# Two instruction orders rewritten in a two-layer attention pipeline: an exponential ahead of two copies on ScalarE, and a reciprocal, a transposition and a normalisation moved on VectorE

## The chip, the core and the metric

One core of one Trainium2 chip runs the whole program. The metric is the device time of one execution in microseconds (us); lower is better. The engines work side by side, each through its own queue in program order: TensorE (PE; its weight loads are shown as PEld), VectorE (DVE), ScalarE (ACT), GpSimd (POOL) and SyncE (SP, which here only issues DMAs). Queues meet at semaphores: an instruction that waits holds everything behind it on its own engine.

## What is computed

Four blocks follow each other on x, 32 batches of 128 tokens by 128 features in float32. The last two run together in the stage that the change touches:

```python
# L2, "wide": 16 heads of 64, pre-norm, keys and values from the context (96 features)
h = _layernorm(x, gamma, beta)
Q = (h @ Wq).reshape(B, NQ, 16, 64); K = (context @ Wk)...; V = (context @ Wv)...
attn = softmax(einsum('bihd,bjhd->bhij', Q, K), axis=-1) * scale
x = x + einsum('bhij,bjhd->bihd', attn, V).reshape(B, NQ, 1024) @ Wo + bo
# L3, "narrow": 16 heads of 8, no norm
q, k, v = x @ Wq.T, context @ Wk.T, context @ Wv.T      # split into 16 heads of 8
x = softmax(q @ k.T * 8 ** -0.5) @ v, heads joined, @ Wo.T + bo + x
```

## The kernel before, in words

`wide_and_narrow` is a software pipeline written out by hand. Each engine has a function `step(t)` that is called for t from -4 to 34, and each call does a part of several batches: `w_...(t.plus(1))` is the part of the wide layer for batch t+1, `n_...(t.plus(-2))` a part of the narrow layer for batch t-2. Steps 5 to 26 are a hardware loop whose body is two steps (an odd t and then an even t); the others are written out once each. Steps 32 and later run `tail_step`.

Scores of a batch are computed in two halves of 8 heads, called slots. For the wide layer:

- **Slot 0.** VectorE takes the row maxima (`w_row_maxima(.,0)`, L1727) and negates them (`w_negate_maxima`, L1738: 8 numbers a row, SBUF to SBUF). ScalarE computes the exponentials with the negated maximum as bias and the row sums as a by-product (`w_exponentiate_0`, L1571, in two parts r = 0 and r = 1 of 4 heads each). VectorE takes reciprocals of the sums (`w_invert(.,0)`, L1774), GpSimd multiplies them in (`w_divide`, L1947, 1024 numbers a row), VectorE transposes in 32x32 squares (`w_turn_squares`, L1794), and SP sends the result through DRAM and back.
- **Slot 1.** VectorE subtracts the row maxima itself (`w_subtract_maxima`, L1748), ScalarE exponentiates (`w_exponentiate_1`, L1588), VectorE sums (`w_add_up`, L1759) and takes reciprocals (`w_invert(.,1)`, also L1774); then GpSimd divides and VectorE transposes, as above.

All other results of TensorE go through a ring of 4 PSUM banks, filled in a fixed order, of which the part that matters is

```python
order = [("w.PV0", -1, "act"), ("w.PV1", -1, "act"), ("w.q0", 2, "act"), ("w.k0", 2, "act"),
         ("n.T0", -3, "act"), ("n.T1", -3, "act"), ("w.Wo", -1, "dve"), ("n.T2", -3, "act"), ...
```

The name is followed by the lag of the batch and by the engine that empties the bank. A fill waits (`start_fill`) until the fill four places ahead of it has been emptied: `n.T0` waits for `w.PV0`, `n.T1` for `w.PV1`, `w.Wo` (the output projection of the wide layer, L1483) for `w.q0`, `n.T2` for `w.k0`. ScalarE empties `w.q0` and `w.k0` in `w_projections(.,0)` (copies into `w_qT` and `w_kT`, L1560, a helper's line that many copies share). `n.T0` and `n.T1` exist from step 3 on, and `w.q0` up to step 29.

TensorE's order in a step is: wide scores (L1371), `w.PV0`, `w.PV1` (L1443), `w.q0`, `w.k0` (L1405), `n.T0`, `n.T1` (L1398), `w.Wo` (L1483), narrow scores (`n_score`, L1388, which wait for both parts of `w_exponentiate_0`), `n.T2`, `n.T3`, the narrow layer's weighing `n.PV` (L1456), and projections and values up to `n.v` (L1433, which waits for `n_finish` on VectorE, L1823) and `w.hT` (L1470).

GpSimd's order in a step is: `w_divide(t, 1)`, which waits for `w_invert(t, 1)`; a small copy; `w_divide(t+1, 0)`; `w_add_bias`; `n_copy_rows` (which waits for `w_finish` on VectorE, L1817, and on which the transposition `n.hT` on TensorE, L1475, waits); `n_add_bias` (which waits for `n_finish`); the layer norm's deviation; `n_set_keys_apart` (L1939); `w_stage_context` (L1929).

`w_normalise` (L1722) is a subtraction and multiplication with two numbers of each row, 128 numbers a row, SBUF to SBUF.

Of the kernel before, what the change touches and what calls it, by code (L numbers as in the profile page):

```python
# [1205 lines left out]
def wide_and_narrow(nc, W, N, x, ctxT, ident, minus_half, eps, head_mask, waits, store):  # L1206
# [26 lines left out]
    def here(at, lag):  # L1233
        return 0 <= at.n + lag < BATCHES

    with ExitStack() as ctx:
# [78 lines left out]
        def bank(name, at):  # L1315
            return ring_banks[:, ring.bank(name, at), :]

        def await_filled(engine, name, at):
            engine.wait_ge(filled[ring.engine[name]], ring.count(name, at))
# [7 lines left out]
        def w_slot(at, s):  # L1327
            return w_probs[:, at.n % 2, s, :, :]
# [227 lines left out]
        def _(act):  # L1556
            nc.scalar.activation(table_loader[:, :], eps[:, :], ACT.Exp)

            def copied(to, src):
                nc.scalar.activation(to, src, ACT.Copy).then_inc(emptied["act"], 1)  # L1560

            def w_exponentiate_0(at, r):
                if r == 0:
                    act.wait_ge(w_neg_max_ready, at.times(1, 1))
                    if at.n >= 1:
                        act.wait_ge(w_inverted[0], at.times(1, 0))
                    if at.n >= 2:
                        act.wait_ge(w_squares_turned, at.times(2, -3))
                for i in range(GROUP):
                    h = GROUP * r + i  # L1570
                    done = nc.scalar.activation(w_slot(at, 0)[:, h, :], scores[:, 0, r, i, :], ACT.Exp, scale=W.scale,  # L1571
                                                bias=w_neg_max[:, h:h + 1], accum_out=w_sums[:, r, 0, i:i + 1])
                done.then_inc(w_exp_ready[0], 1)
# [20 lines left out]
            def w_projections(at, n):  # L1594
                for name, to in ((f"w.q{n}", w_qT), (f"w.k{n}", w_kT)):
                    await_filled(act, name, at)
                    copied(to[:, at.n % 2, 4 * n:4 * n + 4, :].rearrange("p c t -> p (c t)"), bank(name, at))
# [5 lines left out]
            def w_weighted(at, s):  # L1603
                await_filled(act, f"w.PV{s}", at)
                copied(w_oT[:, GROUP * s:GROUP * (s + 1), :].rearrange("p c t -> p (c t)"), bank(f"w.PV{s}", at))
# [52 lines left out]
            def step(t):  # L1658
                if t.n >= BATCHES:
                    tail_step(t)  # L1660
                    return
                if here(t, 1):
                    w_exponentiate_0(t.plus(1), 0)
                if here(t, -1):
                    w_weighted(t.plus(-1), 0)
                    w_weighted(t.plus(-1), 1)
                if here(t, 2):
                    w_projections(t.plus(2), 0)
                if here(t, 1):
                    w_exponentiate_0(t.plus(1), 1)  # L1670
                if here(t, -3):
                    n_turned_probs(t.plus(-3), 0)
                    n_turned_probs(t.plus(-3), 1)
                if here(t, 1):
                    w_exponentiate_1(t.plus(1))
                if here(t, -3):
                    n_turned_probs(t.plus(-3), 2)
                    n_turned_probs(t.plus(-3), 3)
                    n_turned_inverses(t.plus(-3))
                if here(t, -2):  # L1680
                    n_exponentiate_0(t.plus(-2), 0)
                if here(t, -1):
                    n_turned_h(t.plus(-1))
                if here(t, 2):
                    w_projections(t.plus(2), 1)
                if here(t, -2):
                    n_exponentiate_0(t.plus(-2), 1)
                if here(t, -1):
                    n_projections(t.plus(-1))
                if here(t, -2):  # L1690
                    n_exponentiate_1(t.plus(-2))
                if here(t, 1):
                    w_values(t.plus(1), 0)
                    w_values(t.plus(1), 1)
                if here(t, -2):
                    n_values(t.plus(-2))

            steps(act, step)

        @block.vector  # L1700
        def _(dve):
# [7 lines left out]
            def w_statistics(at):  # L1709
                p = at.n % 2  # L1710
                nc.vector.bn_stats(stats[:, p, :], x[:, at.index, :]).then_inc(stats_ready, 1)
                dve.wait_ge(stats_ready, at.times(1, 1))
                nc.vector.memset(wait_carrier[:, :], 0.0)
                nc.vector.bn_aggr(moments[:, p, :], stats[:, p, :]).then_inc(moments_ready, 1)
# [42 lines left out]
            def w_add_up(at):  # L1757
                dve.wait_ge(w_exp_ready[1], at.times(1, 1))
                nc.vector.tensor_reduce(w_sums[:, :, 1, :], w_slot(at, 1).rearrange("p (r i) k -> p r i k", r=2),  # L1759
                                        AX.X, ALU.add).then_inc(w_sum_ready, 1)  # L1760
# [6 lines left out]
            def w_invert(at, s):  # L1767
                if s == 0:
                    dve.wait_ge(w_exp_ready[0], at.times(2, 2))
                else:  # L1770
                    dve.wait_ge(w_sum_ready, at.times(1, 1))
                if at.n >= 1:
                    dve.wait_ge(w_divided[s], at.times(1, 0))
                nc.vector.reciprocal(w_inv_sum[:, :, s, :], w_sums[:, :, s, :]).then_inc(w_inverted[s], 1)  # L1774
# [8 lines left out]
            def n_repeat_inverses(at):  # L1783
                dve.wait_ge(n_inverted[0], at.times(1, 1))
                dve.wait_ge(n_inverted[1], at.times(1, 1))
                nc.vector.tensor_copy(n_inv_wide[:, :, :],
                                      n_inv_sum[:, :, :, :].rearrange("p r s i -> p (r s i)").unsqueeze(2)
                                      .to_broadcast([TOKENS, HEADS, NARROW])).then_inc(n_inv_wide_ready, 1)

            def w_turn_squares(at, s):  # L1790
                dve.wait_ge(w_divided[s], at.times(1, 1))
                if at.n >= 1:
                    dve.wait_ge(w_relayed[s], at.times(16, 0))
                nc.vector.transpose(w_squares[:, :, SLOT_HEADS * s:SLOT_HEADS * (s + 1), :]  # L1794
                                    .rearrange("p j h a -> p h j a"),
                                    w_slot(at, s).rearrange("p h (j b) -> p h j b", b=SQUARE)
                                    ).then_inc(w_squares_turned, 1)
# [45 lines left out]
            def step(t):  # L1843
                if t.n >= BATCHES:
                    tail_step(t)
                    return
                if here(t, 1):
                    w_row_maxima(t.plus(1), 0)
                    w_negate_maxima(t.plus(1))
                if here(t, 0):  # L1850
                    w_invert(t, 1)
                if here(t, 1):
                    w_row_maxima(t.plus(1), 1)
                    w_subtract_maxima(t.plus(1))
                if here(t, -3):
                    n_add_up(t.plus(-3))
                    n_invert(t.plus(-3), 1)
                    n_repeat_inverses(t.plus(-3))
                if here(t, 3):
                    w_normalise(t.plus(3))  # L1860
                if here(t, 1):
                    w_invert(t.plus(1), 0)
                if here(t, 0):
                    w_turn_squares(t, 1)
                if here(t, 4):
                    w_statistics(t.plus(4))
                if here(t, -1):
                    w_finish(t.plus(-1))
                if here(t, -2):
                    n_row_maxima(t.plus(-2), 0)  # L1870
                    n_negate_maxima(t.plus(-2))
                if here(t, 1):
                    w_turn_squares(t.plus(1), 0)
                if here(t, -2):
                    n_row_maxima(t.plus(-2), 1)
                if here(t, -3):
                    n_weighted(t.plus(-3))
                if here(t, -2):
                    n_subtract_maxima(t.plus(-2))
                if here(t, 1):  # L1880
                    w_add_up(t.plus(1))
                if here(t, -3):
                    n_finish(t.plus(-3))
                if here(t, 3):
                    w_turned_h(t.plus(3))
                if here(t, -2):
                    n_invert(t.plus(-2), 0)

            steps(dve, step)

        @block.gpsimd
# [386 lines left out]
```

## Time and profile before

| | |
|---|---|
| median of 3 runs | 1738.39 us (1737.04 to 1739.44) |
| the profiled execution: its own time | 1737.04 us |
| its span in the trace | 1735.3 us |
| busy over the span | PE 94%, PEld 78%, DVE 76%, ACT 72%, POOL 39% |
| the stage of the change (`wide_and_narrow`) | first wide scores at 1146.2 us, to the end of the span |

The span is what the records cover; the execution's own time is 1.7 us more. Busy shares are means over four blocks; only the last 590 us or so belong to the stage that the change touches. In rows of the trace, the first number is the start in us from the start of the span, the second the duration; idle time of the engine before the row stands in square brackets with what ended it.

### The profile page before, as it was taken

The page shows a single profiled execution, that of the slowest core. Times are in us where ns is not written, and L with a number is a line of the kernel's source. Part 1 is how long each engine was busy: PE and PEld are TensorE (multiplying, and loading weights), DVE is VectorE, ACT ScalarE, POOL GpSimd, SP SyncE. Part 2 cuts the span into 40 slices and gives each one's busy share as a digit, 9 for nine tenths or more (in the row PEclk, how much of TensorE's full clock was granted, in tenths as well). Part 3 has the DMA queues.
Part 4 walks back from the last instruction along what each step waited for, and adds up shares of the span by engine and source line. Part 5 has one row for each costly group of instructions (what it writes and reads, how often), then busy time and mean ns, then how long its engine had stood idle before and what let it go on. Part 6 is the DMA issues. An engine that isn't in the chain of part 4 may idle for free. (4 is left out here: it accounts for less than half of the span.)

```text
span 1735.3 us, 48956 instructions
## 1 busy us (share of the span) xinstructions
PE 1632.6 (94%) x16520; PEld 1349.1 (78%) x16520; DVE 1315.0 (76%) x2408; ACT 1244.4 (72%) x3858; POOL 677.3 (39%) x946
## 2 busy tenths in 40 slices
PE   7999999999999999889899998978999999999997
PEld 6888888788888888779677777867787878787875
DVE  5777777777777777747588886656888888888885
ACT  4777777677777777623488886446888888888885
POOL 3444444454444444423222222633343434343431
PEclk9999999999999999999999999999999999999999
DMA  6777777777777667720000000013434343444441
GB/s 193 198 188 185 190 193 190 212 208 204 195 185 188 188 186 187 207 76 0 1 2 0 0 0 1 1 53 123 135 113 136 113 136 114 128 121 121 129 133 50
DMA packets 230717, 216.30 MB, mean 125 GB/s; under 512 B 19874, under 2 KB 228324, under 8 KB 230628
## 3 DMA queue, kind: packets, MB, share of 16 engines
q1 hardware_dynamic: 230628, 215.17, 44.7%
q8 instruction: 49, 0.80, 0.2%
q14 instruction: 40, 0.33, 0.1%
HBM read 112.34 MB, written 102.76 MB: 124 GB/s over the span
## 5 line engine op out<-in xcount | busy, mean ns | idle before, releaser
L658 ACT ACTIVATE L_probs<-L_scores,L_neg_max 128x128 f32<-128x128 f32 x512 | 182.7, 386 | 133.7 <-DVE L_neg_max L740 133.7
L854 POOL TENSOR_TENSOR L_probs<-L_probs,L_inv_sum 128x1024 f32<-128x1024 f32 x128 | 242.8, 1897 | 87.7 <-DVE L_inv_sum L760 87.7
L734 DVE TENSOR_REDUCE L_row_max<-L_scores 128x8 f32<-128x1024 f32 x128 | 156.2, 1220 | 42.4 <-PE L_scores L534 42.4
L1947 POOL TENSOR_TENSOR L2L_w_probs<-L2L_w_probs,L2L_w_inv_sum 128x1024 f32<-128x1024 f32 x64 | 121.4, 1896 | 156.1 <-DVE L2L_w_inv_sum L1774 156.1
L766 DVE STREAM_TRANSPOSE L_squares<-L_probs 128x1024 f32<-128x1024 f32 x128 | 156.7, 1224 | 0.3 <-POOL L_probs L854 0.3
L581 PE MATMUL L_ring<-L_probsT,L_v 128*64 128x128 f32 x2048 | 127.4, 276 | 10.1 <-issue 10.1
L581 PEld LDWEIGHTS L_ring<-L_probsT,L_v 128*64 128x64 f32 x2048 | 110.8, 137 | 30.5 <-issue 28.6
L534 PE MATMUL L_scores<-L_kT,L_qT 64*128 64x128 f32 x2048 | 131.8, 278 | 0.9 <-ACT L_kT L647 0.9
L534 PEld LDWEIGHTS L_scores<-L_kT,L_qT 64*128 64x128 f32 x2048 | 119.4, 188 | 12.5 <-ACT L_oT L647 8.2
L750 DVE TENSOR_REDUCE L_sums<-L_probs 128x8 f32<-128x1024 f32 x64 | 78.1, 1220 | 65.2 <-ACT L_probs L665 65.2
L1571 ACT ACTIVATE L2L_w_probs<-L2L_scores,L2L_w_neg_max 128x128 f32<-128x128 f32 x256 | 90.3, 370 | 45.6 <-DVE L2L_w_neg_max L1738 45.6
L658 ACT ACTIVATION_READ_ACCUMULATOR L_probs<-L_scores,L_neg_max 128x1 f32 x512 | 115.7, 226 | 0.0
L647 ACT ACTIVATE L_oT<-L_ring 128x512 f32<-128x512 f32 x128 | 76.6, 599 | 47.1 <-PE L_ring L581 47.0
L1582 ACT ACTIVATE L2L_n_probs<-L2L_scores,L2L_n_neg_max 128x128 f32<-128x128 f32 x256 | 90.5, 374 | 11.1 <-DVE L2L_n_neg_max L1744 9.6
L1188 POOL TENSOR_TENSOR L_k_apart<-L_kT,quad_mask 128x512 f32<-128x512 f32 x32 | 33.3, 1040 | 157.1 <-ACT L_kT L1059 157.1
L1113 DVE TENSOR_REDUCE L_row_max<-L_scores 128x8 f32<-128x1024 f32 x64 | 78.1, 1220 | 21.4 <-PE L_scores L975 21.3
L1727 DVE TENSOR_REDUCE L2L_w_row_max<-L2L_scores 128x8 f32<-128x1024 f32 x64 | 76.7, 1199 | 22.7 <-PE L2L_scores L1371 22.7
L1059 ACT ACTIVATE L_probsT<-L_ring 128x512 f32<-128x512 f32 x128 | 69.4, 597 | 30.0 <-PE L_ring L987 29.6
L647 ACT ACTIVATE L_kT<-L_ring 128x512 f32<-128x512 f32 x128 | 76.8, 600 | 19.0 <-PE L_ring L542 19.0
L647 ACT ACTIVATE L_qT<-L_ring 128x512 f32<-128x512 f32 x128 | 76.2, 595 | 16.1 <-PE L_ring L542 10.8
L1560 ACT ACTIVATE L2L_n_probsT<-L2L_ring 128x512 f32<-128x512 f32 x128 | 69.8, 609 | 16.9 <-PE L2L_ring L1398 16.9
L1923 POOL TENSOR_TENSOR L2L_n_x_bias<-L2L_n_rows_h,bias_L 128x128 f32<-128x128 f32 x32 | 14.6, 455 | 172.4 <-DVE x L1823 172.2
(220 smaller groups left out, 4610.8 us busy)
## 6 DMA issues: line engine op xcount, KB each, us to landing
L_relay<-L_squares SPq DMA_DIRECT2D x128, 512.0 KB, 3.4
L_probsT<-L_relay SPq DMA_DIRECT2D x512, 128.0 KB, 3.6
L2L_relay<-L2L_w_squares SPq DMA_DIRECT2D x64, 512.0 KB, 3.5
L2L_w_probsT<-L2L_relay SPq DMA_DIRECT2D x256, 128.0 KB, 2.9
out_x<-x SPq DMA_DIRECT2D x32, 64.0 KB, 2.8
L0a_wq<-in_L_xattn_Wq SPq DMA_DIRECT2D x2, 256.0 KB, 3.0
L0a_wk<-in_L_xattn_Wk SPq DMA_DIRECT2D x2, 256.0 KB, 3.9
L0a_wv<-in_L_xattn_Wv SPq DMA_DIRECT2D x1, 512.0 KB, 6.5
```

What stands on the lines that cost most here:

```text
L534: last = nc.tensor.matmul(scores[:, s, r, i, :], q[part, i, at.n % 2, :], k[part, i, at.n % 2, :], start=True, stop=True, tile_position=(h ...
L581: last = nc.tensor.matmul(to[WIDE * r:WIDE * (r + 1), TOKENS * i:TOKENS * (i + 1)], v[:, at.n % 2, WIDE * h:WIDE * (h + 1)], probsT[:, at. ...
L647: nc.scalar.activation(to, src, ACT.Copy).then_inc(emptied["act"], 1)
L658: done = nc.scalar.activation(slot_probs(at, 0)[:, n, :], scores[:, 0, r, i, :], ACT.Exp, scale=layer_of(at).scale, bias=neg_max[:, n:n + ...
L734: nc.vector.tensor_reduce(row_max[:, s, :], slot(s), AX.X, ALU.max).then_inc(max_ready[s], 1)
L750: nc.vector.tensor_reduce(sums[:, :, 1, :], slot_probs(at, 1).rearrange("p (r i) k -> p r i k", r=2), AX.X, ALU.add).then_inc(sum_ready, 1)
L766: nc.vector.transpose(squares[:, at.n % 2, :, SLOT_HEADS * s:SLOT_HEADS * (s + 1), :] .rearrange("p j h a -> p h j a"), slot_probs(at, s). ...
L854: nc.gpsimd.tensor_tensor(to, to, inv_sum[:, :, s, :].unsqueeze(3) .to_broadcast([TOKENS, 2, GROUP, TOKENS]), ALU.mult).then_inc(divided, 1)
L1113: nc.vector.tensor_reduce(row_max[:, s, :], scores[:, s, :, :, :].rearrange("p r i k -> p (r i) k"), AX.X, ALU.max).then_inc(max_ready[s], 1)
L1571: done = nc.scalar.activation(w_slot(at, 0)[:, h, :], scores[:, 0, r, i, :], ACT.Exp, scale=W.scale, bias=w_neg_max[:, h:h + 1], accum_out ...
L1582: done = nc.scalar.activation(n_slot(at, 0)[:, h, :], scores[:, 0, r, i, :], ACT.Exp, scale=N.scale, bias=n_neg_max[:, h:h + 1], accum_out ...
L1947: nc.gpsimd.tensor_tensor(to, to, w_inv_sum[:, :, s, :].unsqueeze(3) .to_broadcast([TOKENS, 2, GROUP, TOKENS]), ALU.mult).then_inc(w_divid ...
```

## The change

Only the order of calls in two `step` functions changes; no instruction is added or removed. On ScalarE, the second part of `w_exponentiate_0` goes ahead of the copies of `w.q0` and `w.k0`. On VectorE, `w_invert(.,1)` moves from behind `w_negate_maxima` of the next step to directly behind `w_add_up`; `w_turn_squares(t, 1)` goes ahead of `w_invert(t+1, 0)`; and `w_statistics` and `w_normalise` go behind both.

```diff
             def step(t):            # ScalarE
                 if here(t, -1):
                     w_weighted(t.plus(-1), 0)
                     w_weighted(t.plus(-1), 1)
+                if here(t, 1):
+                    w_exponentiate_0(t.plus(1), 1)
                 if here(t, 2):
                     w_projections(t.plus(2), 0)
-                if here(t, 1):
-                    w_exponentiate_0(t.plus(1), 1)
                 if here(t, -3):
                     n_turned_probs(t.plus(-3), 0)
...
             def step(t):            # VectorE
                 if here(t, 1):
                     w_row_maxima(t.plus(1), 0)
                     w_negate_maxima(t.plus(1))
-                if here(t, 0):
-                    w_invert(t, 1)
-                if here(t, 1):
                     w_row_maxima(t.plus(1), 1)
                     w_subtract_maxima(t.plus(1))
                 if here(t, -3):
                     n_add_up(t.plus(-3))
                     n_invert(t.plus(-3), 1)
                     n_repeat_inverses(t.plus(-3))
+                if here(t, 0):
+                    w_turn_squares(t, 1)
+                if here(t, 1):
+                    w_invert(t.plus(1), 0)
+                if here(t, 4):
+                    w_statistics(t.plus(4))
                 if here(t, 3):
                     w_normalise(t.plus(3))
-                if here(t, 1):
-                    w_invert(t.plus(1), 0)
-                if here(t, 0):
-                    w_turn_squares(t, 1)
-                if here(t, 4):
-                    w_statistics(t.plus(4))
                 if here(t, -1):
                     w_finish(t.plus(-1))
...
                 if here(t, 1):
                     w_add_up(t.plus(1))
+                    w_invert(t.plus(1), 1)
                 if here(t, -3):
                     n_finish(t.plus(-3))
```

## Rows read from the trace of the kernel before

**Rows 1.** Busy time of each engine in a stretch of 23 steps.

```profile
core 0: us, PE busy (x) PEld busy (x) DVE busy (x) ACT busy (x) POOL busy (x), PEclk, DMA share, GB/s
1206.00:1609.00 403.00, 383.42 (x4207) 318.31 (x4203) 334.19 (x576) 339.90 (x1173) 162.81 (x229) 1.00 0.41 124
```

**Rows 2.** What TensorE waited for in that stretch.

```profile
PE L2L_ring L1456 <- ACT L2L_n_probsT L1560: 16.1, 23, 0.7
```

**Rows 3.** Timeline: the negations of steps 5 and 25.

```profile
1241.13 0.17 DVE L1738 TENSOR_SCALAR L2L_w_neg_max<-L2L_w_row_max 128x8 f32<-128x8 f32 x1
...
1592.43 0.17 DVE L1738 TENSOR_SCALAR L2L_w_neg_max<-L2L_w_row_max 128x8 f32<-128x8 f32 x1
```

**Rows 4.** Timeline of step 13 (odd), rows around the change.

```profile
1381.66 0.17 DVE L1738 TENSOR_SCALAR L2L_w_neg_max<-L2L_w_row_max 128x8 f32<-128x8 f32 x1
...
1382.14 1.89 POOL L1947 TENSOR_TENSOR L2L_w_probs<-L2L_w_probs,L2L_w_inv_sum 128x1024 f32<-128x1024 f32 x1 [1.53 <-DVE L2L_w_inv_sum L1774]
...
1384.36 0.63 ACT L1560 ACTIVATE L2L_w_qT<-L2L_ring 128x512 f32<-128x512 f32 x1
...
1385.56 0.36 ACT L1571 ACTIVATE L2L_w_probs<-L2L_scores,L2L_w_neg_max 128x128 f32<-128x128 f32 x1
...
1385.74 1.95 PE L1483 MATMUL L2L_ring<-L_wo,L2L_w_oT 128*128 128x128 f32 x16
...
1386.93 1.10 ACT L1560 ACTIVATE L2L_n_probsT<-L2L_ring 128x512 f32<-128x512 f32 x2
1387.09 0.20 DVE L1774 RECIPROCAL L2L_w_inv_sum<-L2L_w_sums 128x8 f32<-128x8 f32 x1 [0.45 <-ACT L2L_w_probs L1571]
...
1387.62 1.14 PE L1388 MATMUL L2L_scores<-L2L_n_k_apart,L2L_n_qT 32*128 32x512 f32 x8
...
1395.65 0.28 DVE L1823 TENSOR_TENSOR x<-L2L_ring,L2L_n_x_bias 128x128 f32 x1
...
1396.09 0.39 PE L1433 MATMUL L2L_ring<-L_wvT,L2L_n_cT 96*128 96x128 f32 x2
```

**Rows 5.** Timeline of step 14 (even), the same places.

```profile
1398.99 0.17 DVE L1738 TENSOR_SCALAR L2L_w_neg_max<-L2L_w_row_max 128x8 f32<-128x8 f32 x1
...
1399.35 1.90 POOL L1947 TENSOR_TENSOR L2L_w_probs<-L2L_w_probs,L2L_w_inv_sum 128x1024 f32<-128x1024 f32 x1 [0.79 <-DVE L2L_w_inv_sum L1774]
...
1401.61 0.63 ACT L1560 ACTIVATE L2L_w_qT<-L2L_ring 128x512 f32<-128x512 f32 x1
...
1403.16 1.95 PE L1483 MATMUL L2L_ring<-L_wo,L2L_w_oT 128*128 128x128 f32 x16
```

**Rows 6.** Timeline of step 30, which has no copies of w.q0 and w.k0.

```profile
1680.54 1.09 ACT L1560 ACTIVATE L2L_w_oT<-L2L_ring 128x512 f32<-128x512 f32 x2
...
1681.73 2.02 PE L1483 MATMUL L2L_ring<-L_wo,L2L_w_oT 128*128 128x128 f32 x16 [0.28 <-ACT L2L_w_oT L1560]
```

**Rows 7.** Two instructions of VectorE over the whole run: least, median, greatest ns.

```profile
L1120 DVE TENSOR_SCALAR L_neg_max<-L_row_max x32: 171/172/1032, 854.1 to 1057.2; 128x8 f32<-128x8 f32 x32
...
L1786 DVE COPY L2L_n_inv_wide<-L2L_n_inv_sum x32: 227/227/1869, 1210.3 to 1730.4; 128x128 f32<-128x128 f32 x32
```

**Rows 8.** Timeline: the longest case of each, and GpSimd beside it.

```profile
854.02 1.04 POOL L1188 TENSOR_TENSOR L_k_apart<-L_kT,quad_mask 128x512 f32<-128x512 f32 x1 [2.25 <-ACT L_kT L1059]
854.05 1.03 DVE L1120 TENSOR_SCALAR L_neg_max<-L_row_max 128x8 f32<-128x8 f32 x1
...
1692.86 1.90 POOL L1947 TENSOR_TENSOR L2L_w_probs<-L2L_w_probs,L2L_w_inv_sum 128x1024 f32<-128x1024 f32 x1
1692.97 1.87 DVE L1786 COPY L2L_n_inv_wide<-L2L_n_inv_sum 128x128 f32<-128x128 f32 x1
```

**Rows 9.** Timeline of the filling of the pipeline: TensorE's three longest gaps, steps 1 and 2.

```profile
1172.01 1.97 PE L1443 MATMUL L2L_ring<-L2L_w_probsT,L2L_w_v 128*64 128x128 f32 x16 [4.23 <-ACT L2L_w_oT L1560]
...
1181.58 0.33 PE L1475 MATMUL L2L_ring<-ident,L2L_n_rows_h 128*128 128x128 f32 x1 [3.15 <-POOL L2L_n_rows_h L1911]
...
1198.41 0.33 PE L1475 MATMUL L2L_ring<-ident,L2L_n_rows_h 128*128 128x128 f32 x1 [1.67 <-POOL L2L_n_rows_h L1911]
```

## The prediction

> **What bounds the kernel now.** I read first the busy times of a stretch in the stage's steady part, then what TensorE waited for there. TensorE has a matmul running for 383.4 of 403.0 us at full granted clock [rows 1], and its one regular wait is 0.7 us a step in front of the narrow weighing [rows 2]. So a step lasts as long as TensorE's own list of work, plus that bubble, plus under 0.3 us of small gaps. Twenty steps pass between the negations of steps 5 and 25, (1592.43 - 1241.13)/20 = 17.57 us a step [rows 3]. VectorE runs close behind: `n_finish` ends at 1395.93, and `n.v`, which waits for it, starts its matmul at 1396.09, with a weight load of about 0.1 ahead of it [rows 4]. So VectorE has almost no slack there, but it isn't what TensorE waits for. The reader is to see that an edit on ScalarE or VectorE can gain only what TensorE waits, and can lose as soon as it delays something TensorE needs.
>
> **ScalarE: four exponentials ahead of two copies.** Nothing is added. In step 13 the group r = 1 starts at 1385.56 and the next copy at 1386.93: 1.37 us for four [rows 4]. They waited for nothing new before (their bias has been there since the first group), so they now start where `w.q0`'s copy started and push that copy back by 1.37: from 1384.36 to 1385.73 in step 13, from 1401.61 to 1402.98 in step 14 [rows 4, 5]. The copy takes 0.63 by its rows, or 0.60 if I take the second of the pair of the same size, 1.10 less about 0.5 between the two starts [rows 4]; with 0.60 it ends at 1386.33 and 1403.58.
>
> Who waits for it: the bank of `w.q0` is the one `w.Wo` fills. Before, `w.Wo` started at 1385.74 and 1403.16 directly behind TensorE's previous work, with the copy long over. The lag from such a copy to this matmul can be read in step 30, where `w.Wo` does wait for ScalarE: the pair of copies ends at 1680.54 + 1.09 = 1681.63 and the matmul starts at 1681.73, 0.10 later [rows 6]. So `w.Wo` can start at 1386.43 and 1403.68: 0.69 and 0.52 late, mean 0.60. Everything behind it on TensorE (narrow scores, `n.T2`, `n.T3`, the bubble that waits for their copies, all projections, the next wide scores) moves by the same, because the next bubble is a round trip that starts with TensorE's own `n.T2` and cannot absorb it. The group r = 1 was needed by the narrow scores at 1387.62, and was over at 1386.93 [rows 4]; being earlier by 1.2 gains nothing there. This holds in the steps that have both `w.q0` and `n.T0`, 3 to 29: 27 x 0.60 = 16.3 us lost. Lower bound 0 (if the copy were early enough), upper 27 x 0.69 = 18.6.
>
> **VectorE: the transposition ahead of the reciprocal, the normalisation behind both.** The transposition of slot 1 fills the time that `w_invert(t+1, 0)` waited for ScalarE, 0.45 us in step 13 [rows 4], and the reciprocal comes out about where it was. VectorE is dense behind it, but the narrow maxima now wait for TensorE's later scores, so what VectorE gains is not handed on. `w_normalise` now falls into GpSimd's division of slot 0, which matters by the next part; it costs nothing visible, since `w_finish` behind it waits for the late `w.Wo` anyway. `w_invert(., 1)` adds its 0.20 [rows 4] in front of `n_finish`, that is 0.20 off a slack that the 0.60 of TensorE's delay has just opened: 0, upper bound 27 x 0.20 = 5.4 if that slack isn't there.
>
> **GpSimd: the division of slot 1 starts earlier, and meets the negation.** This is the expensive part. `w_divide(t, 1)` is the first of GpSimd's step and waited for the reciprocal behind the negation: GpSimd stood idle 1.53 us until 1382.14 in step 13 and 0.79 until 1399.35 in step 14 [rows 4, 5]. It had been free since 1380.61 and 1398.56, that is 1.05 and 0.43 us before the negations at 1381.66 and 1398.99. With the reciprocal taken at the end of the step before, the division starts as soon as GpSimd is free (0.05 later, my estimate for a satisfied wait), and its 1.90 us then cover the negation.
>
> What happens to a small float32 TENSOR_SCALAR from SBUF to SBUF that starts while GpSimd is at work: the narrow layer's negation in the stage before, same shape, takes 172 ns in the median and 1032 at most [rows 7]; the 1032 is the one that started 0.03 behind a GpSimd multiplication, and it ended 0.02 behind that one's end [rows 8]. A COPY that takes 227 ns in the median took 1869 when it started inside this very division, and it too ended 0.1 us behind its end [rows 7, 8]. The negation L1738 would be the first to be held in this way 27 times over. Its end becomes the division's end plus 0.02: 1380.66 + 1.90 + 0.02 = 1382.58 in place of 1381.83 (0.75 late), and 1398.61 + 1.92 = 1400.53 in place of 1399.16 (1.37 late). Late next is the first group of exponentials, which waited for this negation and nothing else, then the copies of `w.PV0` and `w.PV1`, then group r = 1, then the copy of `w.q0`, and then `w.Wo`: the delay comes on top of the 0.60, since that chain already ends last at `w.Wo`. Odd and even steps average 1.06. Steps 5 to 26: 22 x 1.06 = 23.3. In the five peeled steps GpSimd is free earlier (less work behind `n_finish`, other gaps), so that the division covers less; bounds 0 and 1.37, I take 0.65: 5 x 0.65 = 3.3. Together 26.6. Lower bound 0 (not held at all), upper 27 x 1.37 = 37.0.
>
> The Trainium skill states the same as a rule ("SBUF — State Buffer", section "SBUF: two separate sides"): VectorE and GpSimd share a pair of ports as an exclusive lock for a whole instruction, and a VectorE instruction in a two-port mode waits it out; by "VectorE: DVE Perf Modes", section "Mode 2×_2P — use both read ports for one tensor", a float32 tensor_scalar within SBUF is in such a mode. By that rule the hold is certain, and the sum is the one below; without it, the sum is the first rival's.
>
> **Filling and draining.** In steps 1 and 2 the long gaps of TensorE stand: 4.23 us for the relayed slot 1 of batch 0 (its transposition now goes earlier), 3.15 and 1.67 for `n_copy_rows` behind the slot 0 division, which waits for the second group of exponentials, which waited for copies of late fills [rows 9]. There is no `n.T0` there, so `w.Wo` waits for `w.PV0` and not for `w.q0`. The edits do what they say here. Bounds: 0, and 9.05 for all three gaps; I take half, 4.5 us gained. In step 30 and later the order barely differs: 0.
>
> **The sum.** + 16.3 + 26.6 - 4.5 = + 38.4. The profiled execution took 1737.04 us by its own time (span 1735.3); that gives 1775.4, and the median of the runs lies 1.35 above that execution: 1776.8, so **1777 us**, 2.2% slower.
>
> **Rivals.**
> - *The negation is not held* (it slips through, or GpSimd is free later than I think, past the negation: in even steps 0.43 us decides, in odd ones 1.05, and the loop's jump on GpSimd could eat some). For it: the records of a hold on this shape are few. Against: each instruction that started inside a GpSimd one in [rows 8] shows it. Then 1738.4 + 16.3 - 4.5 = 1750.
> - *The clock falls.* The gap in front of `w.Wo` grows to 1.4 to 1.9 us in each step. After gaps of 0.7 a step the granted clock is 1.00 [rows 1]; the gap of 1.67 [rows 9] is as long as I saw before full-speed matmuls. If some of the work behind the gap ran at the lower of the two levels and cost 0.7 us a step, 27 x 0.7 = 19 more: 1796.
> - *Faster.* VectorE, not TensorE, sets the step, through `n_finish` and `n.v`, whose starts nearly touch; then the idle 0.45 [rows 4] that the transposition fills is handed on, less 0.20 for the reciprocal, 27 x 0.25 = 6.8, with the 4.5 of the filling: 1738.4 - 11.3 = 1727. It decides if the copy of `w.q0` still ends ahead of `w.Wo`'s turn, that is if it is pushed back by under 0.7 us instead of 1.37, and the negation isn't held.
> - *No difference*: losses of about 0.2 us a step against the gain in the filling, 1738.
>
> **Chances.** Forecast 0.70, not held 0.12, clock 0.06, faster 0.08, no difference 0.04. A measurement of this kernel can tell about 0.2% from no change. Faster by more 0.08, within 0.04, slower by more 0.88. The range goes down to the unheld case, 1748, and up to the upper bounds of the hold with nothing gained in the filling, 1738.4 + 18.6 + 37.0 = 1794, of which I take 1792. For the forecast alone I expect 1765 to 1787.
>
> **What would show it.** Right: L1738's median rises from 172 ns to about 0.9 us or more and ends with L1947 of GpSimd; GpSimd's idle in front of the slot 1 division is gone; L1483 waits in nearly every step, 1.4 to 1.9 us, for ScalarE's copy into `w_qT`; the wait of L1774 for L1571 is gone; a step lasts about 19.2 us. Wrong: L1738 stays at 172 ns (then 18.2 a step); L1483 has no wait, or the period is below 17.57. The forecast fails most if the division starts late enough, or if the lower clock shows in the steady part.

## The result, and the profile after

| | before | after |
|---|---|---|
| median | 1738.36 us | 1776.75 us |
| runs | 1737.04 to 1739.44 (4) | 1776.15 to 1779.35 (4) |
| ratio after/before | | 1.0224, 95% interval 1.0206 to 1.0242 |
| profiled execution, own time / span | 1737.04 / 1735.3 us | 1779.3 / 1777.6 us |

The changed kernel is 2.2% slower. Line numbers of GpSimd move by two in it (L1947 is L1945 after).

I read the stretch of steady steps first. These are its busy times (columns as in [rows 1]):

```profile
core 0: us, PE busy (x) PEld busy (x) DVE busy (x) ACT busy (x) POOL busy (x), PEclk, DMA share, GB/s
1206.00:1640.00 434.00, 386.68 (x4113) 310.35 (x4111) 381.86 (x563) 328.73 (x1146) 157.88 (x223) 1.00 0.38 114
```

TensorE's share falls from 383.4/403.0 = 95% to 386.7/434.0 = 89%, at the same granted clock; VectorE's rises from 334.2/403.0 = 83% to 88%, although it was given no instruction more. An engine whose busy time grows without new work has instructions that take longer. What TensorE waited for in the same stretch (in all, times, longest; as in [rows 2]):

```profile
PE L2L_ring L1483 <- ACT L2L_w_qT L1560: 26.8, 22, 1.2
PE L2L_ring L1456 <- ACT L2L_n_probsT L1560: 16.2, 23, 0.7
```

The old bubble in front of L1456 is as it was; a new one of 1.2 us stands in front of `w.Wo` in each step, put down to the copy of `w.q0`. The two instructions of VectorE that grew, over the whole run (least, median and greatest ns):

```profile
L1738 DVE TENSOR_SCALAR L2L_w_neg_max<-L2L_w_row_max x32: 171/939/1461, 1149.4 to 1718.7; 128x8 f32<-128x8 f32 x32
...
L1722 DVE TENSOR_SCALAR L2L_w_rows_h<-x,L2L_moments,L2L_rstd x32: 292/1750/1754, 1141.8 to 1688.2; 128x128 f32 x22, 128x128 f32<-128x128 f32 x10
```

Before, the medians were 172 and 344. The negations of steps 5 and 25 give the length of a step, (1624.48 - 1237.49)/20 = 19.35 us against 17.57 in [rows 3]:

```profile
1237.49 0.74 DVE L1738 TENSOR_SCALAR L2L_w_neg_max<-L2L_w_row_max 128x8 f32<-128x8 f32 x1
...
1624.48 0.94 DVE L1738 TENSOR_SCALAR L2L_w_neg_max<-L2L_w_row_max 128x8 f32<-128x8 f32 x1
```

Step 13 and the start of step 14 in the timeline, for [rows 4, 5]:

```profile
1391.20 1.89 POOL L1945 TENSOR_TENSOR L2L_w_probs<-L2L_w_probs,L2L_w_inv_sum 128x1024 f32<-128x1024 f32 x1
...
1392.18 0.94 DVE L1738 TENSOR_SCALAR L2L_w_neg_max<-L2L_w_row_max 128x8 f32<-128x8 f32 x1
...
1395.38 1.12 PE L1398 MATMUL L2L_ring<-ident,L2L_n_probs 128*128 128x128 f32 x8
...
1397.01 0.65 ACT L1560 ACTIVATE L2L_w_qT<-L2L_ring 128x512 f32<-128x512 f32 x1
...
1397.72 2.05 PE L1483 MATMUL L2L_ring<-L_wo,L2L_w_oT 128*128 128x128 f32 x16 [1.22 <-ACT L2L_w_qT L1560]
...
1398.60 1.90 POOL L1945 TENSOR_TENSOR L2L_w_probs<-L2L_w_probs,L2L_w_inv_sum 128x1024 f32<-128x1024 f32 x1 [5.28 <-DVE L2L_w_inv_sum L1774]
...
1399.02 1.55 DVE L1722 TENSOR_SCALAR L2L_w_rows_h<-x,L2L_moments,L2L_rstd 128x128 f32 x1
...
1399.70 1.14 PE L1388 MATMUL L2L_scores<-L2L_n_k_apart,L2L_n_qT 32*128 32x512 f32 x8
...
1400.91 1.22 DVE L1732 TENSOR_REDUCE L2L_n_row_max<-L2L_scores 128x8 f32<-128x1024 f32 x1
...
1407.53 0.20 DVE L1774 RECIPROCAL L2L_w_inv_sum<-L2L_w_sums 128x8 f32<-128x8 f32 x1
1407.82 0.29 DVE L1823 TENSOR_TENSOR x<-L2L_ring,L2L_n_x_bias 128x128 f32 x1
1408.16 0.30 PEld L1433 LDWEIGHTS L2L_ring<-L_wvT,L2L_n_cT 96*128 96x128 f32 x2 [0.80 <-DVE x L1823]
...
1410.70 1.89 POOL L1945 TENSOR_TENSOR L2L_w_probs<-L2L_w_probs,L2L_w_inv_sum 128x1024 f32<-128x1024 f32 x1
...
1411.16 1.46 DVE L1738 TENSOR_SCALAR L2L_w_neg_max<-L2L_w_row_max 128x8 f32<-128x8 f32 x1
...
1417.14 2.05 PE L1483 MATMUL L2L_ring<-L_wo,L2L_w_oT 128*128 128x128 f32 x16 [1.23 <-ACT L2L_w_qT L1560]
```

GpSimd's division of slot 1 runs from 1391.20 to 1393.09. The negation begins inside it, at 1392.18, and ends at 1393.12, 0.03 behind it; in step 14 the division ends at 1412.59 and the negation at 1412.62. `w_normalise` ends at 1400.57, the slot 0 division at 1400.50. `w.Wo` starts 5.54 us behind the negation's start in place of 4.08, and in step 14 it is 5.98 in place of 4.17.

The filling got shorter: from the negation of step -1 to that of step 3 it takes 50.83 us (1149.40 to 1200.23) instead of 57.49 (1148.67 to 1206.16). And the chain of the work that ended last changed its make-up: PE 27% of the span before,

```profile
PE 19%; ACT 8%; DVE 5%; issue 3%; POOL 0%; ACTq 0%; DVEq 0%; POOLq 0%
```

after. One caution in reading the two spans against each other: they differ by 42.3 us, the medians by 38.4. Part of the surplus sits in the drain, where this one execution had the lower granted clock:

```profile
1747.00:1777.60 30.60, 21.93 (x210) 17.71 (x206) 11.93 (x23) 16.50 (x56) 1.74 (x3) 0.78 0.02 7
```

The corresponding 28.30 us before (1707.0 to 1735.3) had 0.92, with the same 210 matmuls. That is 2.3 us which the order of the steady steps doesn't explain.

### The profile page after: what moved, and what is told of

Its sections match the earlier page's. It is cut to its first block and busy times, and to the rows that moved or that the text cites. A ratio compares the mean times of both kernels' runs of the same rounds, so it can differ in the third digit from the quotient of the medians.

```text
span 1777.6 us, 48945 instructions
## 1 busy us (share of the span) xinstructions
PE 1647.5 (93%) x16520; PEld 1349.7 (76%) x16520; DVE 1383.5 (78%) x2408; ACT 1240.8 (70%) x3858; POOL 676.5 (38%) x946
## 5 line engine op out<-in xcount | busy, mean ns | idle before, releaser
L1945 POOL TENSOR_TENSOR L2L_w_probs<-L2L_w_probs,L2L_w_inv_sum 128x1024 f32<-128x1024 f32 x64 | 121.2, 1894 | 169.9 <-DVE L2L_w_inv_sum L1774 169.9
L1483 PE MATMUL L2L_ring<-L_wo,L2L_w_oT 128*128 128x128 f32 x512 | 65.1, 280 | 33.1 <-ACT L2L_w_qT L1560 31.8
L1727 DVE TENSOR_REDUCE L2L_w_row_max<-L2L_scores 128x8 f32<-128x1024 f32 x64 | 77.9, 1217 | 22.1 <-PE L2L_scores L1371 22.1
L1483 PEld LDWEIGHTS L2L_ring<-L_wo,L2L_w_oT 128*128 128x128 f32 x512 | 59.6, 192 | 39.8 <-ACT L2L_w_qT L1560 38.1
```

The source lines that it names most:

```text
L1483: last = nc.tensor.matmul(to[:, 0:DIM], w_oT[:, c, :], W.wo[:, c, :], start=c == 0, stop=c == chunks - 1)
L1727: nc.vector.tensor_reduce(w_row_max[:, s, :], slot_scores(s), AX.X, ALU.max).then_inc(w_max_ready[s], 1)
L1945: nc.gpsimd.tensor_tensor(to, to, w_inv_sum[:, :, s, :].unsqueeze(3) .to_broadcast([TOKENS, 2, GROUP, TOKENS]), ALU.mult).then_inc(w_divid ...
```

## The experiments

All times are medians in us. The kernel before was run beside each; where two sets of runs have a different median of before, the ratio is the thing to compare.

**ScalarE's edit alone.**

```diff
 # before.py, ScalarE
+                if here(t, 1):
+                    w_exponentiate_0(t.plus(1), 1)
                 if here(t, 2):
                     w_projections(t.plus(2), 0)
-                if here(t, 1):
-                    w_exponentiate_0(t.plus(1), 1)
```

> Only ScalarE's edit: the exponentials r = 1 ahead of the copies of w.q0 and w.k0; VectorE as before. Theory (bank of w.q0 late for w.Wo): w.Wo waits 0.5 to 0.7 us less TensorE's own work in each of 27 steps, a step lasts 17.57 + 0.60 = 18.17, the negation stays at 172 ns; with some of the gain in steps 1 and 2 the time is 1738.4 + 16.3 - 4.5 = 1750 us (1746 to 1755). Rival (the negation's hold makes all of the loss, w.q0's copy has slack): 1734 to 1738.

Measured: 1749.76 us, ratio 1.0066 (1.0049 to 1.0083). A step takes 18.22 us (read from steps 5 and 25 as in [rows 3]; all step lengths below are). What TensorE waited for (1206 to 1600 us), and the negation:

```profile
PE L2L_ring L1456 <- ACT L2L_n_probsT L1560: 15.4, 22, 0.7
PE L2L_ring L1483 <- ACT L2L_w_qT L1560: 9.3, 21, 0.5
```

```profile
L1738 DVE TENSOR_SCALAR L2L_w_neg_max<-L2L_w_row_max x32: 171/172/173, 1150.7 to 1690.7; 128x8 f32<-128x8 f32 x32
```

The step is 0.65 us longer with nothing held, by the wait at `w.Wo`. The filling takes 49.85 us, 7.6 less than before: by these single executions ScalarE's edit makes the whole of the gain there (their granted clocks differ, see the part on the prediction).

**VectorE's edits alone.** The changed kernel with ScalarE's two calls put back.

> Only VectorE's edits; ScalarE as before. The negation is held as in the changed kernel (0.94 us in odd, 1.46 in even steps, i.e. 0.77 and 1.29 late). If the two losses simply add, the time is 1776.8 less 16.3: 1760. If each delay is paid only from where its chain ends last, ScalarE's old order has slack of about 0.65 (odd) and 0.8 (even) in front of w.Wo and 0.6 in front of the narrow scores, so a step loses 0.15 (odd) and 0.7 (even), 12 us in all, less 2 for the filling: 1748 us (1744 to 1754).

Measured: 1779.70 us, ratio 1.0231 (1.0214 to 1.0248). Both expected times were too low, by 19.7 and 31.7 us: VectorE's half alone costs as much as the whole change. A step takes 19.15 us. `w.Wo` isn't waited for at all; TensorE's new wait (1206 to 1600 us) is further on, in the narrow output projection, for VectorE itself:

```profile
PE L2L_ring L1456 <- ACT L2L_n_probsT L1560: 14.0, 20, 0.7
PE L2L_ring L1489 <- DVE L2L_n_oT L1802: 12.7, 19, 0.7
```

```profile
L1738 DVE TENSOR_SCALAR L2L_w_neg_max<-L2L_w_row_max x32: 172/947/1466, 1152.2 to 1721.6; 128x8 f32<-128x8 f32 x32
...
L1722 DVE TENSOR_SCALAR L2L_w_rows_h<-x,L2L_moments,L2L_rstd x32: 295/1750/1755, 1144.6 to 1693.3; 128x128 f32 x22, 128x128 f32<-128x128 f32 x10
```

I had left the hold of `w_normalise` out of this expectation, as the prediction had called it covered. Here it isn't: with `w.Wo` early again, what stands behind the held instructions on VectorE (narrow maxima, `n_weighted`) is what TensorE waits for. The filling takes 58.7 us, none of the gain (at a granted clock of 0.91 there).

**The change, with a wait more.** GpSimd's slot 1 division also waits for the negation of its step.

```diff
 # after.py, GpSimd
             def w_divide(at, s):
                 pool.wait_ge(w_inverted[s], at.times(1, 1))
+                if s == 1 and here(at, 1):
+                    pool.wait_ge(w_neg_max_ready, at.times(1, 2))
```

> The whole change, and one wait more: GpSimd's division of slot 1 also waits for the negation of the same step, so it cannot cover it. Theory (the hold costs 1.06 us a step on top of 0.60): the negation is back at 172 ns, w.Wo still waits in each step, a step lasts about 18.2 us, the time is 1776.8 - 26 = 1750 us (1746 to 1755). Rival (the loss comes from VectorE's denser list or from late relays, not from the hold): an added wait gains nothing, 1777 or more.

Measured: 1750.59 us, ratio 1.0065 (1.0048 to 1.0082). An added wait takes 26 us off. A step takes 18.34 us.

```profile
L1738 DVE TENSOR_SCALAR L2L_w_neg_max<-L2L_w_row_max x32: 171/171/172, 1149.3 to 1692.8; 128x8 f32<-128x8 f32 x32
...
L1722 DVE TENSOR_SCALAR L2L_w_rows_h<-x,L2L_moments,L2L_rstd x32: 292/1749/1753, 1141.7 to 1662.5; 128x128 f32 x22, 128x128 f32<-128x128 f32 x10
```

The hold of `w_normalise` is still there in full and costs little: 18.34 against the 18.22 of ScalarE's edit alone, and most of that is put down to the reciprocal below.

**The change, with another instruction for the negation.** The factor `W.scale` that it leaves out is 1.0 in the wide layer.

```diff
 # after.py, VectorE
-                nc.vector.tensor_scalar(w_neg_max[:, :], w_row_max[:, 0, :], -W.scale, None,
-                                        ALU.mult).then_inc(w_neg_max_ready, 1)
+                nc.vector.tensor_reduce(w_neg_max[:, :], w_row_max[:, 0, :].unsqueeze(2), AX.X, ALU.max,
+                                        negate=True).then_inc(w_neg_max_ready, 1)
```

> The whole change, with the negation made by another instruction (a TENSOR_REDUCE over single elements with its result negated, 128x8 to 128x8, no TENSOR_SCALAR), at the same place beside the same division. Theory (only instructions of the two-port kind are held): it isn't held, takes under 0.25 us in every step, and the time is 1750 us (1746 to 1756) as with the added wait. Rival (anything that VectorE reads or writes in SBUF beside the division is held): it takes 0.9 and 1.5 us in the steps and the time stays at 1777.

Measured: 1751.51 us, ratio 1.0077 (1.0060 to 1.0094), a step of 18.33 us. The new instruction over the whole run, and one case of it in the timeline:

```profile
L1738 DVE TENSOR_REDUCE L2L_w_neg_max<-L2L_w_row_max x32: 160/161/164, 1146.9 to 1689.9; 128x8 f32<-128x8 f32 x32
```

```profile
1415.82 1.89 POOL L1945 TENSOR_TENSOR L2L_w_probs<-L2L_w_probs,L2L_w_inv_sum 128x1024 f32<-128x1024 f32 x1
...
1416.81 0.16 DVE L1738 TENSOR_REDUCE L2L_w_neg_max<-L2L_w_row_max 128x8 f32<-128x8 f32 x1
```

It begins 1 us into the division, reads and writes the same two tiles in SBUF as the old one, and takes 0.16 us. So the overlap as such costs nothing; it is the kind of instruction that is held.

**VectorE's edits alone, without the hold of `w_normalise`.**

```diff
 # VectorE, in both of the next kernels
+                if here(t, 3):
+                    w_normalise(t.plus(3))
                 if here(t, 0):
                     w_turn_squares(t, 1)
                 if here(t, 1):
                     w_invert(t.plus(1), 0)
                 if here(t, 4):
                     w_statistics(t.plus(4))
-                if here(t, 3):
-                    w_normalise(t.plus(3))
```

> Only VectorE's edits, but with w_normalise left in front (before w_turn_squares(t, 1) and w_invert(t+1, 0)), so that GpSimd's slot 0 division doesn't hold it. Theory (with ScalarE's old order the 1779.7 us are two holds in a row on VectorE, 1.0 us a step for the negation and about 0.6 for the normalisation after the idle time it falls into): w_normalise is back at about 0.34 us; the negation's hold is partly covered by slack, a step loses about 0.25 (odd) and 0.66 (even): 1751 us (1746 to 1757). Rival (the hold of w_normalise is covered, as the prediction had it, and the negation makes all of the loss): 1775 to 1780.

Measured: 1756.79 us, ratio 1.0098 (1.0079 to 1.0118), at the upper end of what the theory allowed. A step takes 18.23 us (17.89 in step 13, 18.55 in step 14). The hold of `w_normalise` was thus worth 19.15 - 18.23 = 0.92 us a step in VectorE's edits alone, and what is left, 0.56 and 0.75 us over the steps before, is more than the 0.25 and 0.66 I had put on the negation's hold.

```profile
L1738 DVE TENSOR_SCALAR L2L_w_neg_max<-L2L_w_row_max x32: 171/940/1462, 1149.0 to 1693.8; 128x8 f32<-128x8 f32 x32
...
L1722 DVE TENSOR_SCALAR L2L_w_rows_h<-x,L2L_moments,L2L_rstd x32: 336/342/347, 1139.0 to 1664.2; 128x128 f32 x22, 128x128 f32<-128x128 f32 x10
```

**The whole change, without the hold of `w_normalise`.** The same move, with ScalarE's edit in place.

> The whole change, but with w_normalise left in front in the same way. Theory (two chains of about the same length meet in each step: with ScalarE's edit w.Wo is 0.60 late and covers the hold of the normalisation): no more than 3 us gained, 1774 to 1777 us. Rival (the losses add): 1776.8 less 0.6 x 27 = 1760.

Measured: 1778.59 us, ratio 1.0220 (1.0204 to 1.0236), a step of 19.35 us, and `w_normalise` at 0.34 us:

```profile
L1738 DVE TENSOR_SCALAR L2L_w_neg_max<-L2L_w_row_max x32: 171/938/1462, 1151.1 to 1719.0; 128x8 f32<-128x8 f32 x32
...
L1722 DVE TENSOR_SCALAR L2L_w_rows_h<-x,L2L_moments,L2L_rstd x32: 337/343/347, 1141.1 to 1687.2; 128x128 f32 x22, 128x128 f32<-128x128 f32 x10
```

In the whole change that hold costs nothing at all; taking 1.4 us off one VectorE instruction in each step doesn't move the step by 0.01.

**ScalarE's edit in the filling alone.**

```diff
 # before.py, ScalarE
+                early = t.n < 3
+                if here(t, 1) and early:
+                    w_exponentiate_0(t.plus(1), 1)
                 if here(t, 2):
                     w_projections(t.plus(2), 0)
-                if here(t, 1):
+                if here(t, 1) and not early:
                     w_exponentiate_0(t.plus(1), 1)
```

> ScalarE's edit in the steps before step 3 alone, all else as before. Theory (there w.Wo waits for w.PV0's bank and not for w.q0's, so the edit only brings the exponentials forward): steps 1 and 2 shorten as in the run with ScalarE's edit alone, by 7 us; a steady step stays at 17.57: 1731.5 us (1730 to 1734), faster than both kernels. Rival (the time gained in the filling is lost again at step 3): 1738.

Measured: 1733.09 us, ratio 0.9959 (0.9945 to 0.9972), faster than both kernels. The filling of the profiled execution takes 52.1 us (57.5 before), a steady step 17.57 as before.

**The exponentials between the two copies.**

```diff
 # before.py, ScalarE; w_projections takes the parts to copy
                 if here(t, 2):
-                    w_projections(t.plus(2), 0)
+                    w_projections(t.plus(2), 0, (0,))
                 if here(t, 1):
                     w_exponentiate_0(t.plus(1), 1)
+                if here(t, 2):
+                    w_projections(t.plus(2), 0, (1,))
```

> ScalarE copies w.q0, then computes the exponentials r = 1, then copies w.k0, in all steps; VectorE as before. w.q0's copy keeps its place, and w.k0's bank isn't needed before n.T2, 2 us later. VectorE's wait of 0.45 to 0.95 us for the exponentials gets shorter by 0.5 or more. Theory (TensorE's own list sets a step): a steady step stays at 17.57 within 0.03; with a part of the gain in the filling 1733 to 1738 us. Rival (VectorE sets the step through n_finish and n.v): 0.3 us a step less, 1728 us or below.

Measured: 1734.94 us, ratio 0.9964 (0.9954 to 0.9974). A step takes 17.51 us: 17.21 in step 13 (17.33 before), 17.81 in step 14 (17.80 before). VectorE's waits between 1230 and 1590 us, first before and then here (lines are three further on):

```profile
DVE L2L_w_hT L1807 <- PE L2L_ring L1470: 15.4, 21, 1.2
DVE L2L_w_row_max L1727 <- PE L2L_scores L1371: 15.4, 20, 1.0
DVE L2L_w_inv_sum L1774 <- ACT L2L_w_probs L1571: 13.9, 20, 0.9
```

```profile
DVE L2L_w_hT L1810 <- PE L2L_ring L1470: 20.4, 21, 1.2
DVE L2L_w_row_max L1730 <- PE L2L_scores L1371: 15.4, 20, 1.0
DVE L2L_n_row_max L1735 <- PE L2L_scores L1388: 7.1, 21, 0.7
```

Of the 13.9 us in 20 steps that VectorE no longer waits for ScalarE, it now waits 5.0 + 7.1 = 12.1 for TensorE; 20 steps get shorter by 1.1 us (350.22 against 351.30), the odd ones by 0.12 each. At most that much of the rival "VectorE sets the step" is true; which wait on the way gave the 0.12 isn't shown.

**Both together.**

```diff
 # the kernel of the experiment before this one, ScalarE
+                early = t.n < 3
-                if here(t, 2):
+                if here(t, 2) and not early:
                     w_projections(t.plus(2), 0, (0,))
                 if here(t, 1):
                     w_exponentiate_0(t.plus(1), 1)
+                if here(t, 2) and early:
+                    w_projections(t.plus(2), 0, (0,))
```

> Before step 3, ScalarE's exponentials r = 1 go ahead of both copies (as in the run with the edit in the filling alone); from step 3 on, between the copies of w.q0 and w.k0. VectorE as before. The steady step should be that of the run with w.q0's copy first, 17.51 us (17.21 odd, 17.81 even), and the filling that of the other run: 1733 less 0.06 x 27 = 1731.5 us (1730 to 1734), 0.4% under the kernel before. If the two gains are the same one, it is 1733 to 1735.

Measured: 1732.57 us, ratio 0.9956 (0.9943 to 0.9970); a step of 17.51 us, a filling of 49.35. It is the lowest of all, but its interval overlaps those of the two it is made of.

| kernel | median | ratio to before | step | filling |
|---|---|---|---|---|
| before | 1738.36 | | 17.57 | 57.5 |
| the change | 1776.75 | 1.0224 | 19.35 | 50.8 |
| ScalarE's edit alone | 1749.76 | 1.0066 | 18.22 | 49.9 |
| VectorE's edits alone | 1779.70 | 1.0231 | 19.15 | 58.7 |
| change + wait for the negation | 1750.59 | 1.0065 | 18.34 | 50.5 |
| change, negation by TENSOR_REDUCE | 1751.51 | 1.0077 | 18.33 | 50.5 |
| VectorE's edits, `w_normalise` in front | 1756.79 | 1.0098 | 18.23 | 56.6 |
| change, `w_normalise` in front | 1778.59 | 1.0220 | 19.35 | 49.4 |
| ScalarE's edit in the filling | 1733.09 | 0.9959 | 17.57 | 52.1 |
| exponentials between the copies | 1734.94 | 0.9964 | 17.51 | 55.2 |
| both of these | 1732.57 | 0.9956 | 17.51 | 49.4 |

The fillings are of one execution each, and the granted clock in them is not the same in all; "ScalarE's edit in the filling" and "both of these" have the same order of calls up to step 3, and still differ by 2.7 us.

## Why the prediction was right, and where it was off

- **Time and sign.** 1777 forecast, 1776.75 measured, in the 70% case. That the number agrees so closely is partly luck, since terms were off in both directions. In the two traces the 27 steps from the negation of step 3 to that of step 30 took 518.45 us in place of 472.78, which is 45.7 more and not 42.9, and the filling gave 6.7 and not 4.5. Together that is 39.0. The other 3.3 us between the spans lie ahead of the first negation (0.7) and behind that of step 30 (2.6).
- **ScalarE's edit, +0.60 a step.** Right in place and nearly in size: 0.65 a step measured with that edit alone. With it `w.Wo` starts 4.78 - 4.08 = 0.70 later behind the negation in step 13 and 4.69 - 4.17 = 0.52 in step 14, as forecast (0.69 and 0.52). Step 14 lost another 0.11 behind `w.Wo`, which the forecast left out and whose cause stays open. It was worked out by following one bank of the ring to the fill four places on. The alternative, that the exponentials are wanted early by somebody, holds only in the filling.
- **The negation held.** The mechanism is shown from two sides: a wait that keeps the two instructions apart, and another instruction that may overlap, each take 25 to 26 us off. The size per step was forecast as 0.75 late in odd and 1.37 in even steps; the records give 0.94 - 0.17 = 0.77 and 1.46 - 0.17 = 1.29. In time it was worth 19.35 - 18.34 = 1.01 a step against 1.06. In the peeled steps 3, 4 and 27 to 29 the negation took 0.39, 1.04, 1.38, 1.04 and 0.38 us, 3.4 us over 0.17 each against 3.3; that 0.65 a step was a guess between bounds. What made it visible ahead was to ask of the earlier division what it would now lie beside, and to look for the greatest duration of the same kind of instruction and not for its median [rows 7, 8].
- **The sign at `w.Wo`.** The forecast wanted a wait of 1.4 to 1.9 us there, and the rows have 1.22 and 1.23. The start is late as forecast, 5.54 - 4.08 = 1.46 and 5.98 - 4.17 = 1.81 us against 1.44 and 1.89, but the wait counts from the end of the matmuls ahead, 1395.38 + 1.12 = 1396.50 in step 13. Before, `w.Wo` started at 1385.74 [rows 4], 0.16 ahead of their end, by this row:

```profile
1384.86 1.04 PE L1398 MATMUL L2L_ring<-ident,L2L_n_probs 128*128 128x128 f32 x8
```

A delay and the wait that it leaves in a trace aren't the same length.

- **`w_normalise` at nothing.** Right for this change (19.35 us a step with and without its hold), but the sentence had only half of the reason. It is covered by the late `w.Wo`, and a kernel without that lateness pays for it, by 0.92 us a step. The step that failed was my expectation of VectorE's edits alone, which took the cover along to a kernel where it was gone.
- **The reciprocal at nothing, upper bound 5.4.** This was mis-sized. In the odd steps `w.Wo` to the next negation takes 18.98 - 5.54 = 13.44 us against 17.33 - 4.08 = 13.25 before, and the added wait leaves it at 18.23 - 4.78 = 13.45 while ScalarE's edit alone has 18.01 - 4.78 = 13.23. So its 0.20 us come out in odd steps; in even ones the same difference is 13.76 - 13.74 = 0.02. Of the 27 steps 14 are odd, so it is 14 x 0.2 + 13 x 0.02 = 3.1 us. That it is the reciprocal and not another of VectorE's moves is the likeliest reading (the slack I had assumed at `n.v` is gone in the rows of step 13, where L1433 starts 0.05 behind the end of L1823); no run moved it alone.
- **The filling, -4.5.** Too small: 57.49 - 50.83 = 6.7 us in the profiled executions, and 7.6 with ScalarE's edit alone. It had been put at half of three gaps for want of a better rule. The granted clock plays a part that this guess left out. The same 399 matmuls were busy 44.9 us before at a mean of 0.94, and 43.8 us after at 0.97:

```profile
1149.40:1200.23 50.83, 43.82 (x399) 35.73 (x399) 43.33 (x63) 34.90 (x120) 24.16 (x32) 0.97 0.45 136
```

How much the clock can make is seen in two kernels that have the same order up to step 3, the one with ScalarE's edit in the filling and then "both together":

```profile
1155.02:1207.12 52.10, 44.97 (x398) 36.76 (x399) 36.59 (x61) 34.96 (x120) 22.68 (x31) 0.93 0.43 132
```

```profile
1150.63:1199.98 49.35, 42.28 (x399) 34.15 (x399) 36.70 (x61) 34.74 (x120) 22.64 (x31) 1.00 0.45 140
```

So 2.7 us of a difference between two fillings can come without any change of order. That the gain is real rests on the medians of the run with ScalarE's edit in the filling alone, 0.4% below before.

- **The clock rival** did not come: with a wait of 1.2 us more in each step the steady part stays at 1.00.
- **The Trainium skill's lock** ("SBUF — State Buffer", section "SBUF: two separate sides") would have the loser blocked until the winner's whole instruction is over, and these traces agree: both kinds of held instruction end 0.03 to 0.07 us behind the division in the rows above, and the TENSOR_REDUCE isn't held.

What stays open: why VectorE's edits alone, without the hold of `w_normalise`, cost 0.56 us in odd steps where I could account for 0.25. The idle time that the negation's hold could have fallen into was waiting for ScalarE, which the hold delays as well, so it doesn't shrink by the full 0.45; that argument has the right direction and wasn't tried by itself.

## What to carry to other kernels

An order is a set of overlaps, not only a set of dependencies: when an edit lets one engine start sooner, list what it will now run beside, and look up the greatest duration of those instructions in the old trace, since one outlier of 1 us in 32 may be the price of the new order in every step. Follow a delayed copy through the buffer it frees, not only to its readers. And when two chains are of almost the same length, halves of a change don't add: here the two halves cost 11 and 41 us, and together 38.

## What the runs showed of the hardware

- A small TENSOR_SCALAR in float32 from SBUF to SBUF (128x8 or 128x128) that starts inside the GpSimd division (a TENSOR_TENSOR of 1.9 us) ends with it: 171 ns become up to 1461, 344 become 1750. In the trace of the change all 30 negations that started inside a division ended 0.02 to 0.04 us behind it, and all 29 such normalisations 0.07 to 0.09. A TENSOR_REDUCE on the same tiles takes 161 ns in the same place, and the row maxima L1727 (128x1024, read from PSUM) keep their 1.2 us beside the divisions.
- In the filling and the drain the same matmuls in the same order take different times from one execution to another. In the filling it is 45.0 us busy at a mean granted clock of 0.93 against 42.3 at 1.00, by the two rows above. From the negation of step 30 to the end, 454 matmuls were busy 45.2 us at 0.87 in the trace of the change and 42.1 at 0.94 in the one with `w_normalise` in front, which has the same calls there; a comparison of two single spans carries that.
